# The first layer's opening reordered: shifts and low-rank input product of the second half ahead of the mixing of the first half, and a square root first of all on ScalarE

## The chip, the cores and the metric

The kernel runs on one core of one Trainium2 chip. The metric is the device time in microseconds (us) of one launch; the kernel before takes 772.1 us (median of 3 runs, 771.15 to 772.38). Five engines share the work: PE (TensorE, matrix products into PSUM), DVE (VectorE), ACT (ScalarE), POOL (GpSimd), and SP, which here only issues transfers. Each runs its own list of instructions strictly in the order written, and they wait for each other on semaphores.

## The reference

Four layers follow each other on x of shape 4 x 256 x 256: an RWKV block, a cross attention with an MLP, a second RWKV block and a second cross attention. The change touches only the opening of the first RWKV block, which computes, with `state` a few rows of the context:

```python
xa = _ln(x, ln1_w, ln1_b)
sx = jnp.concatenate([state[:, 1:2] - xa[:, :1], xa[:, :-1] - xa[:, 1:]], axis=1)
xxx = jnp.tanh((xa + sx * maa_x) @ maa_w1).reshape(b, l, 5, DM)
xxx = jnp.einsum('blfd,fde->blfe', xxx, maa_w2)
xm = xa[:, :, None] + sx[:, :, None] * (maa_stack + xxx)
xk, xw, xv, xr, xg = (xm[:, :, j] for j in range(5))
w = jnp.exp(-jnp.exp(time_decay + jnp.tanh(xw @ td_w1) @ td_w2)).reshape(b, l, h, s_)
r, k, v = (xr @ Wr.T), (xk @ Wk.T), (xv @ Wv.T)
g = jax.nn.silu(xg @ Wg.T)
```

After it come the recurrence over the 256 tokens with r, k, v and w, a group norm, the output product and the block's feed-forward part.

## The kernel before, in words

Channels lie on the 128 partitions in two chunks (c = 0, 1). The batch of 4 is cut into two halves (hf = 0, 1) of two sequences, so that one half is 512 columns wide, and a tile of one half is 128 x 1024. The opening of layer 0 passes through these steps, for each half:

- **The layer norm.** PE means (L479, L480), DVE centres (L1012), ACT squares (L1403) and copies the edge token (L1419), PE sums the squares to a variance (L487), ACT takes the root (L1407), DVE the reciprocal (L1016), PE spreads it over the tokens (L474), DVE scales (L1020), ACT applies weight and bias (L1412) into `xaP`. Both halves go through it in turn.
- **The shift.** DVE subtracts neighbouring tokens into `sx` (L1036) and forms `xa + sx * maa_x` in `xc` with two instructions, one for each chunk (L1041). It is the fourth and last stage of DVE's `layer_norm`.
- **The low-rank input product.** `maa1` (L512) on PE: two products over both chunks, eight matmul instructions in the trace (L468, L469). ACT takes the tanh into `sq` (L1430, `lora`).
- **The mixing.** Ten units (five mixes, two chunks): PE multiplies `sq` by `maa2` into one of four PSUM banks (L530, two instructions in the trace each), DVE adds the mix's vector and multiplies by `sx` into `xm` (L1052, called dx here), and after each pair POOL adds `xa` (L1708). From the fifth unit on, PE waits until DVE has emptied the bank.
- **The projections** (L540): td1, r, td2, k, v, g and the bonus product, which PE starts once all ten dx are done.

The order of all this is written out by hand. PE's `rwkv` (L660) runs both norms, `maa1` of half 0, two mixes (four units) of half 0, `maa1` of half 1, and then the other three mixes and the projections of half 0. DVE's `rwkv` (L1163) runs seven norm stages, the last being the shift of half 0, waits for `sel_ready`, takes the first mix of half 0, then the fourth norm stage of half 1 (the shift), and then the rest of half 0's mixing. The wait for `sel_ready` is there because the constants `sel` land in the place of `xm` and POOL copies them out (L1723). ACT's `rwkv` (L1482) waits for three early loads, runs its norm stages for both halves in turn, and then the tanh of half 0 and that of half 1. The mixing of half 1 goes beside the recurrence of half 0, much later. All loads of this layer are issued by SP at the start of the kernel. The second RWKV layer has an order of its own, in the `else` branches.

Of the kernel before, what the change touches and what calls it, by code (L numbers as in the profile page):

```python
# [33 lines left out]
ACT = mybir.ActivationFunctionType  # L34
# [87 lines left out]
def build(nc, d):  # L122
    ctx_stack = ExitStack()
    with ctx_stack:
        def sb(name, shape, dt=F32, stack=ctx_stack):
            return stack.enter_context(nc.sbuf_tensor(name, shape, dt))

        def sem(name):
            return ctx_stack.enter_context(nc.semaphore(name))
# [14 lines left out]
        tg = sb("tg", [P, 1])  # L144
# [86 lines left out]
        s = namedtuple("Signals", names)(*[sem(n) for n in names])  # L231
# [24 lines left out]
        def in_turn(one, other):  # L256
            for _ in one:
                yield
                next(other)
                yield  # L260

        def run(order, **stages):
            for name in order:
                next(stages[name])
# [4 lines left out]
        def W(name, kt, m, width=P):  # L269
            return wr[:, WOFF[name] + kt * (WSIZES[name] // CH) + m:][:, 0:width]  # L270
# [7 lines left out]
        def K(name, i=0, width=P):  # L278
            return con[:, COFF[name] + i * width:COFF[name] + (i + 1) * width]
# [8 lines left out]
        def acol(at, name, c=0, width=1):  # L288
            off = (A1OFF if at == 0 else A3OFF)[name]
            return av[at][:, off + c:off + c + width]  # L290
# [103 lines left out]
        def to_end(steps):  # L394

            for _ in steps:
                pass
# [65 lines left out]
        def _(pe):  # L463
            mm = nc.tensor.matmul

            def over_channels(bank, lhsT, rhs):

                mm(PS[:, bank, :], lhsT(0), rhs(0), start=True, stop=False)  # L468
                return mm(PS[:, bank, :], lhsT(1), rhs(1), start=False, stop=True)  # L469
# [26 lines left out]
            def layer_norm(ly, hf):  # L496

                l, B = NORMS * ly + hf, 4 * hf
                if ly == 0:
                    pe.wait_ge((s.ld_x0, s.ld_x1)[hf], 16)  # L500
                else:
                    pe.wait_ge(s.mlp_out, hf + 1)
                norm_mean(half(X, hf), PS[:, B, :])
                yield
                norm_variance(l, half(sq, hf), B + 1)
                yield
                if l == 0:
                    pe.wait_ge(s.ld_pick, 16)
                norm_spread(l, PS[:, B, :], rst[:, hf])
                yield  # L510

            def maa1(ly, hf):  # L512
                st, B = HALVES * ly + hf, 4 * hf
                if hf == 0:
                    pe.wait_ge(s.ld_w0a if ly == 0 else s.ld_w1, 16)
                pe.wait_ge(s.xin_ready, CH * (st + 1))
                for m in range(2):
                    last = over_channels(B + 2 + m, lambda kt: W("maa1", kt, m * P), lambda kt: xc[:, CH * hf + kt])
                last.then_inc(s.maa1_ready, 1)
# [140 lines left out]
            def rwkv(ly, begin):  # L660
                norm1, project = layer_norm(ly, 1), projections(ly, 0)
                if ly == 0:
                    pe.wait_ge(s.ld_mean, 16)
                    norm0 = layer_norm(ly, 0)
                    for stage in (norm0, norm1, norm0, norm1, norm0, norm1):
                        next(stage)


                if ly == 0:
                    maa1(ly, 0)  # L670
                    for stage in (project, project):
                        next(stage)
                else:

                    for stage in (norm1, project, norm1, project, project, norm1, project, project, project):
                        next(stage)
                maa1(ly, 1)
                to_end(project)
                second = projections(ly, 1)
                first, last = in_turn(finish(ly, 0), finish(ly, 1)), in_turn(finish(ly, 2), finish(ly, 3))  # L680
                recurrence(ly, 0, second, PE_PROJECT)
                to_end(second)
                recurrence(ly, 1, first, PE_FINISH)
                run(PE_END, first=first, last=last, begin=begin)
# [312 lines left out]
            for ly in range(2):  # L997

                begin = attention(ly)
                rwkv(ly, begin)  # L1000
                to_end(begin)
                if ly == 0:
                    mlp()
# [3 lines left out]
        def _(dve):  # L1007
# [14 lines left out]
            def layer_norm(ly, hf):  # L1022

                l, i, B = NORMS * ly + hf, SHIFTS * ly + hf, 4 * hf
                norm_centre(l, half(xc, hf), half(X, hf), PS[:, B, :])
                yield
                norm_inverse(l, rst[:, hf])
                yield
                norm_scale(l, half(xc, hf), PS[:, B, :])
                yield  # L1030
                if l == NORMS:
                    dve.wait_ge(s.ld_vec1, 16)

                dve.wait_ge(s.xa_ready, CH * (l + 1))
                xh = half(xaP, hf)
                v.tensor_tensor(tok(half(sx, hf)), xh[:, :, :, 0:SEQ], xh[:, :, :, 1:SEQ + 1], ALU.subtract)\  # L1036
                    .then_inc(s.sx_ready, 1)
                dve.wait_ge(s.sx_ready, i + 1)
                for c in range(CH):
                    n = CH * hf + c  # L1040
                    v.scalar_tensor_tensor(tok(xc[:, n:n + 1]), tok(sx[:, n:n + 1]), vcol(ly, "maa_x", c),  # L1041
                                           xaP[:, n:n + 1, :, 1:SEQ + 1], ALU.mult, ALU.add).then_inc(s.xin_ready, 1)
                yield
# [119 lines left out]
            def rwkv(ly, begin):  # L1163
                if ly == 0:
                    dve.wait_ge(s.ld_x0, 16)
                    dve.wait_ge(s.ld_x1, 16)
                    dve.wait_ge(s.ld_vec0, 16)
                norm1, project = layer_norm(ly, 1), projections(ly, 0)
                if ly == 0:
                    norm0 = layer_norm(ly, 0)  # L1170
                    for stage in (norm0, norm1, norm0, norm1, norm0, norm1, norm0):
                        next(stage)
                    dve.wait_ge(s.sel_ready, 1)
                    for stage in (project, norm1):
                        next(stage)
                else:
                    for stage in (norm1, project, norm1, project, project, norm1, project, project, norm1):
                        next(stage)
                to_end(project)
                second = projections(ly, 1)  # L1180
                first, last = in_turn(finish(ly, 0), finish(ly, 1)), in_turn(finish(ly, 2), finish(ly, 3))
                recurrence(ly, 0, second, DVE_PROJECT)
                to_end(second)
                recurrence(ly, 1, first, DVE_FINISH)
                if ly == 0:
                    dve.wait_ge(s.ld_av0, 16)
                    v.tensor_scalar(qb[:, :], acol(0, "q_b", 0, CH), 1.0 / HD, None, ALU.mult).then_inc(s.qb_ready, 1)
                run(DVE_END, first=first, last=last, begin=begin)
# [209 lines left out]
        def _(act):  # L1398
            a = nc.scalar.activation
# [27 lines left out]
            def lora(ly, hf):  # L1427
                st, B = HALVES * ly + hf, 4 * hf
                act.wait_ge(s.maa1_ready, st + 1)
                a(half(sq, hf), PS[:, B + 2:B + 4, :], ACT.Tanh).then_inc(s.th_ready, 1)  # L1430
# [50 lines left out]

            def rwkv(ly, begin):  # L1482
                if ly == 0:
                    act.wait_ge(s.ld_vec0, 16)
                    act.wait_ge(s.ld_edge, 16)
                    act.wait_ge(s.ld_pick, 16)
                norm1 = layer_norm(ly, 1)
                if ly == 0:
                    norm0 = layer_norm(ly, 0)
                    for stage in (norm0, norm1, norm0, norm1, norm0, norm1):  # L1490
                        next(stage)
                lora(ly, 0)
                to_end(norm1)
                lora(ly, 1)
                act.wait_ge(s.edges_ready, ly + 1)
                for hf in range(HALVES):
                    projections(ly, hf)
                first, last = in_turn(finish(ly, 0), finish(ly, 1)), in_turn(finish(ly, 2), finish(ly, 3))
                run(ACT_END, first=first, last=last, begin=begin)
# [455 lines left out]
```

## Time and profile before

| | |
|---|---|
| time, median of 3 runs | 772.1 us (771.15 to 772.38) |
| the profiled execution: its own time, its span | 771.07 us, 769.1 us |
| mean granted TensorE clock | 0.949 of full speed |
| PE busy | 665.0 us (86%) |
| DVE busy | 487.8 us (63%) |
| ACT busy | 314.9 us (41%) |
| POOL busy | 216.9 us (28%) |
| chain that ended last | PE 62%, DVE 28%, ACT 5%, issue 3%, DMA 1% |

The span runs from the first to the last instruction of the profiled execution; the 1.97 us between it and that execution's time lie around it. The chain is followed back from the last instruction: at each step to what released it, or to the instruction before it on its engine. A busy PE is not PE at its peak, since its clock is granted at one of two levels (1.2 and 2.4 GHz, shown as 0.50 and 1.00).

### The profile page before, as it was taken

What the parts mean: (1) busy time and instruction counts of PE and PEld (TensorE: products, weight loads), DVE (VectorE), ACT (ScalarE), POOL (GpSimd) and SP (SyncE); (2) the same over time, 40 slices, a digit from 0 to 9 for tenths busy, and PEclk for the clock granted to TensorE, in tenths of its full rate; (3) what the DMA queues carried; (4) which work ended last, traced back from release to release, by engine and by line L of the source; (5) the groups of instructions that cost most, each with busy time, mean ns of one, the idle gap of its engine ahead of it and who ended that gap; (6) DMA issues with size and microseconds to landing.
All of it is one profiled execution on the core that took longest, in us unless ns stands there. A gap on an engine that the chain in (4) does not pass through costs nothing.

```text
span 769.1 us, 9895 instructions
## 1 busy us (share of the span) xinstructions
PE 665.0 (86%) x3944; PEld 423.8 (55%) x3944; DVE 487.8 (63%) x649; ACT 314.9 (41%) x459; POOL 216.9 (28%) x247
## 2 busy tenths in 40 slices
PE   4599797778968999999889999798978789899986
PEld 2234445556845556666456775344445467667754
DVE  2534968986666776677514355449689856666753
ACT  2213042132415765656644443240420335486651
POOL 1140773432102222211113351406733320121100
PEclk9799998979988999999979999999989799999999
DMA  9600000000010000000000013000000000000000
GB/s 336 269 0 1 1 0 1 1 0 2 1 61 1 3 2 2 3 2 2 2 1 1 1 56 123 0 1 0 1 1 0 1 1 1 0 4 3 17 16 28
DMA packets 4693, 18.18 MB, mean 24 GB/s; under 512 B 1188, under 2 KB 2726, under 8 KB 3496
## 3 DMA queue, kind: packets, MB, share of 16 engines
q1 hardware_dynamic: 4648, 17.55, 6.1%
q8 instruction: 32, 0.52, 0.3%
q14 instruction: 13, 0.11, 0.0%
HBM read 16.24 MB, written 1.05 MB: 22 GB/s over the span
## 4 chain that ended last, share of the span: by engine, by line
PE 62%; DVE 28%; ACT 5%; issue 3%; DMA 1%; SPq 0%; POOL 0%; DVEq 0%
PE PS L613 6%; PE PS L468 6%; PE PS L845 5%; PE PS L469 5%; DVE mx L1278 4%; DVE PS L1082 4%; PE PS L859 4%; PE PS L801 3%; PE PS L826 3%; PE PS L725 2%; PE PS L530 2%; PE PS L716 2%; PE PS L878 2%; PE PS L735 2%; DVE xm L1052 2%
## 5 line engine op out<-in xcount | busy, mean ns | idle before, releaser
L1278 DVE TENSOR_REDUCE mx<-PS 128x2 f32<-128x1024 f32 (+1 forms) x96 | 117.1, 1220 | 49.1 <-PE PS L801 35.5
L1566 ACT ACTIVATE probs<-PS 128x1024 f32<-128x1024 f32 x96 | 98.0, 1021 | 59.9 <-PE PS L826 59.7
L1778 POOL CAST mxs<-mx 128x8 fp32r<-128x8 f32 x32 | 6.1, 191 | 202.8 <-DVE mx L1278 202.8
L1708 POOL TENSOR_TENSOR xm<-xm,xaP 128x1024 f32<-128x1024 f32 x20 | 45.2, 2271 | 31.0 <-DVE xm L1052 31.0
L845 PE MATMUL PS<-probs,vp 128*32 128x256 f32 x768 | 52.9, 395 | 0.0
L587 PE MATMUL PS<-vhi,sel 128*128 128x512 f32 x64 | 38.4, 601 | 16.3 <-DVE xc L1097 4.9
L826 PE MATMUL PS<-qst,kst 64*128 64x256 f32 x384 | 41.2, 292 | 9.9 <-ACT probs L1566 8.7
L1082 DVE TENSOR_TENSOR PS<-PS,kS 128x512 f32<-128x512 f32 x64 | 43.5, 685 | 9.4 <-PE PS L590 9.3
L826 PEld LDWEIGHTS PS<-qst,kst 64*128 64x128 f32 x384 | 33.9, 189 | 17.6 <-ACT probs L1566 12.7
L1716 POOL TENSOR_TENSOR sq<-sq,rr 128x512 f32<-128x512 f32 x16 | 20.4, 1276 | 81.9 <-DVE sq L1097 81.9
L468 PE MATMUL PS<-xm,wr 128*128 128x512 f32 x72 | 38.8, 621 | 5.4 <-DVE xm L1052 4.5
L801 PE MATMUL PS<-kst,qst 64*128 64x512 f32 x128 | 33.5, 518 | 9.6 <-DVE mx L1278 8.0
L530 PE MATMUL PS<-sq,wr 128*128 128x512 f32 x80 | 37.3, 603 | 1.1 <-ACT sq L1430 1.1
L469 PE MATMUL PS<-xm,wr 128*128 128x512 f32 x72 | 37.5, 603 | 0.0
L1052 DVE SCALAR_TENSOR_TENSOR xm<-PS,vec,sx 128x512 f32<-128x512 f32 x40 | 28.2, 738 | 14.2 <-PE PS L530 13.4
L613 PE MATMUL PS<-xm,wr 128*128 128x256 f32 x128 | 32.1, 411 | 2.9 <-DVE xm L1153 2.9
L1591 ACT ACTIVATE qst<-PS,con 128x512 fp32r<-128x512 f32 x32 | 22.0, 686 | 27.9 <-PE PS L786 26.5
L1800 POOL TENSOR_TENSOR hid_parts<-aug,hid_parts 128x512 fp32r<-128x512 f32 x16 | 20.5, 1281 | 43.6 <-DVE hid_parts L1345 31.5
L587 PEld LDWEIGHTS PS<-vhi,sel 128*128 128x128 f32 x64 | 12.9, 201 | 35.9 <-issue 8.7
L859 PE MATMUL PS<-On,wa 128*128 128x256 f32 x128 | 32.4, 391 | 0.0
L613 PEld LDWEIGHTS PS<-xm,wr 128*128 128x128 f32 x128 | 25.9, 207 | 11.7 <-DVE xm L1153 8.0
L801 PEld LDWEIGHTS PS<-kst,qst 64*128 64x128 f32 x128 | 12.6, 191 | 31.7 <-issue 17.4
(214 smaller groups left out, 1528.3 us busy)
## 6 DMA issues: line engine op xcount, KB each, us to landing
wa<-in_wa SPq DMA_DIRECT2D x1, 3328.0 KB, 23.5
wr<-in_w SPq DMA_DIRECT2D x3, 1024.0 KB, 4.9
xm<-in_sel SPq DMA_DIRECT2D x1, 1536.0 KB, 10.4
wr<-in_w SPq DMA_DIRECT2D x1, 1280.0 KB, 13.1
wa<-in_wa SPq DMA_DIRECT2D x1, 1280.0 KB, 7.7
wr<-in_w SPq DMA_DIRECT2D x1, 1152.0 KB, 5.2
X<-in_x SPq DMA_DIRECT2D x2, 512.0 KB, 5.3
C<-in_ctx SPq DMA_DIRECT2D x1, 1024.0 KB, 16.4
```

The lines of the kernel that those rows point to most:

```text
L468: mm(PS[:, bank, :], lhsT(0), rhs(0), start=True, stop=False)
L469: return mm(PS[:, bank, :], lhsT(1), rhs(1), start=False, stop=True)
L530: mm(PS[:, B + i % 4, :], wr[:, WOFF["maa2"] + j * DIM + c * P:][:, 0:P], sq[:, CH * hf + j // 4], start=True, stop=True).then_inc(s.mix_r ...
L587: mm(PS[:, bank, :], R("spread", j), vhi[:, n], start=True, stop=False)
L613: last = mm(PS[:, bank, c * SEQ:(c + 1) * SEQ], W(name, kt, c * P), src[:, kt], start=kt == 0, stop=kt == CH - 1)
L801: last = mm(PS[:, 2 + e, :], qst[rows, G % SLOTS, t, qt * P:(qt + 1) * P], kst[rows, G % SLOTS, t, :], start=True, stop=True)
L826: last = mm(PS[:, e, i * SEQ:(i + 1) * SEQ], kst[rows, G % SLOTS, t, kt * P:(kt + 1) * P], qst[rows, G % SLOTS, t, :], start=True, stop=True)
L845: last = mm(PS[32 * h:32 * h + 32, 4, (G % 2) * SEQ:(G % 2 + 1) * SEQ], vp[:, place, block + kt, head * VW:head * VW + 32], probs[:, G % 2 ...
L859: last = mm(PS[:, bank, 0:SEQ], A("o", og, DIM, c * P, P), On[:, og], start=og == 0, stop=og == GROUPS - 1)
L1082: v.tensor_tensor(PS[:, bank, :], PS[:, bank, :], kS[:, CH * hf + u // S], ALU.mult).then_inc(s.a_ready, 1)
L1278: v.tensor_reduce(out, got, AX_X, ALU.max).then_inc(s.max_ready, 1)
L1566: a(probs[:, G % 2, kk, t].rearrange("p e i q -> p e (i q)"), PS[:, 0:2, :], ACT.Exp)\
```

## The change

On PE and DVE, in layer 0 only, `maa1` and the shift of half 1 stand ahead of all mixing of half 0. On ACT a square root of one column of the constants, written to `tg` (which nothing reads until a tanh of the last layer has overwritten it), stands ahead of everything, behind a wait for the first load.

```diff
@@ PE, rwkv
                 if ly == 0:
                     maa1(ly, 0)
-                    for stage in (project, project):
-                        next(stage)
+                    maa1(ly, 1)
                 else:
 
                     for stage in (norm1, project, norm1, project, project, norm1, project, project, project):
                         next(stage)
-                maa1(ly, 1)
+                    maa1(ly, 1)
                 to_end(project)
@@ DVE, rwkv
                 if ly == 0:
                     norm0 = layer_norm(ly, 0)
-                    for stage in (norm0, norm1, norm0, norm1, norm0, norm1, norm0):
+                    for stage in (norm0, norm1, norm0, norm1, norm0, norm1, norm0, norm1):
                         next(stage)
                     dve.wait_ge(s.sel_ready, 1)
-                    for stage in (project, norm1):
-                        next(stage)
@@ ACT, rwkv
                 if ly == 0:
+                    act.wait_ge(s.ld_mean, 16)
+                    a(tg[:, :], K("mean", 0, 1), ACT.Sqrt)
                     act.wait_ge(s.ld_vec0, 16)
```

## Rows read from the trace of the kernel before

**Rows 1.** Chain of waits, 0 to 52 us: start us, us, what.
```profile
1.18 4.87 DMA X<-in_x
...
15.38 1.28 ACT L1407
...
18.18 2.84 PE PS L474 x16
...
22.26 1.15 DVE sx L1036
...
23.43 1.43 DVE xc L1041 x2
...
24.99 2.05 PE PS L468 x2
...
30.91 1.03 ACT sq L1430
...
31.99 2.00 PE PS L530 x4
...
34.01 0.75 DVE xm L1052
34.76 1.14 DVE sx L1036
...
35.93 3.21 DVE xc L1041 x2
...
50.78 1.10 PE PS L468 x2
```
**Rows 2.** Timeline of PE, 24 to 58 us: start us, us, engine, line, op, tiles.
```profile
29.85 1.02 PE L469 MATMUL PS<-xc,wr 128*128 128x512 f32 x2
31.99 3.70 PE L530 MATMUL PS<-sq,wr 128*128 128x512 f32 x8 [1.11 <-ACT sq L1430]
39.18 1.62 PE L468 MATMUL PS<-xc,wr 128*128 128x512 f32 x2 [3.50 <-DVE xc L1041]
...
44.42 5.31 PE L530 MATMUL PS<-sq,wr 128*128 128x512 f32 x12
...
57.72 1.02 PE L468 MATMUL PS<-xm,wr 128*128 128x512 f32 x2
58.58 1.02 PE L469 MATMUL PS<-xm,wr 128*128 128x512 f32 x2
```
**Rows 3.** Half-microsecond windows, PE: window, length, busy (x), PEclk, DMA share, GB/s.
```profile
29.00:29.50 0.50, 0.50 (x2) 0.56 0.50 213
...
32.50:33.00 0.50, 0.50 (x3) 1.00 0.00 0
...
43.00:43.50 0.50, 0.50 (x2) 0.91 0.00 0
```
**Rows 4.** Timeline of ACT, the norm of both halves, and later in the block.
```profile
11.40 1.28 ACT L1403 ACT_TABLE_LOAD   x1 [11.40 <-DVE xc L1012]
...
14.22 1.06 ACT L1403 ACTIVATE sq<-xc 128x1024 f32<-128x1024 f32 x1 [0.37 <-DVE xc L1012]
...
16.68 0.62 ACT L1407 ACTIVATE rst<-PS,con 128x128 f32<-128x128 f32 x2
...
128.66 0.73 ACT L1462 ACTIVATE rst<-PS,con 128x64 f32<-128x64 f32 x2 [1.14 <-PE PS L628]
147.39 0.63 ACT L1403 ACTIVATE sq<-xc 128x512 f32<-128x512 f32 x1 [18.00 <-DVE xc L1012]
```
**Rows 5.** DVE by line, 30 to 60 us and all: ns min/median/max, first and last start.
```profile
L1052 DVE SCALAR_TENSOR_TENSOR xm<-PS,vec,sx x10: 735/750/752, 33.2 to 49.8; 128x512 f32<-128x512 f32 x10
...
L1041 DVE SCALAR_TENSOR_TENSOR xc<-sx,vec,xaP x8: 740/750/2540, 23.4 to 489.4; 128x512 f32<-128x512 f32 x8
```
**Rows 6.** Timeline of POOL, the mixing of half 0.
```profile
34.84 3.07 POOL L1708 TENSOR_TENSOR xm<-xm,xaP 128x1024 f32<-128x1024 f32 x1 [15.80 <-DVE xm L1052]
...
47.17 6.43 POOL L1708 TENSOR_TENSOR xm<-xm,xaP 128x1024 f32<-128x1024 f32 x3 [4.47 <-DVE xm L1052]
```

## The prediction

> **What bounds the kernel now.** I read the page first: PE holds most of the chain that ended last, but the shares are means over 769 us, and the change lies in the first 51. So I took the chain of waits of that stretch [rows 1]. It shows the opening as one thread passed from engine to engine: the load of X, ACT's table load, the spread of the reciprocals on PE, DVE's shift of half 0, PE's `maa1` of half 0, ACT's tanh, four matmul instructions of mixing, one dx, the shift of half 1 on DVE, PE again, and at 50.78 us the first projection. From there on PE issues the projections without a gap. Then the timeline of PE [rows 2], which shows what PE does while the thread is elsewhere: it stands idle 1.11 us before 31.99 and 3.50 us before 39.18. Then the granted clock in half-microsecond windows [rows 3], because PE's rate depends on it. Then ACT [rows 4] for the table loads, and DVE and POOL [rows 5, 6] for what the moved work meets.
>
> The quantity to forecast is how much earlier than 50.78 us the first projection starts. Everything behind it (projections, recurrence, and all other layers) hangs on it and on nothing of fixed time: the loads of the start have ended by 32.5 us, since the share of DMA is zero from there [rows 3].
>
> **The change part by part.**
>
> *The square root on ACT.* Before, ACT's first instruction is a Square, and the table load for it begins only once its data are there, at 11.40; the Sqrt at 16.68 then needs another load, from 15.38 to 16.66, which is on the chain [rows 1, 4]. Is a Square possible with the Sqrt's table? Later in the block the Sqrt at 128.66 is followed by a Square at 147.39 and these are neighbours on ACT, with no load between [rows 4]. So with a Sqrt first, one table serves both. The load at 11.40 also goes, but this brings nothing of its own: the Square of half 1 starts at 14.22 as soon as DVE has centred, and the Sqrt stands behind it on ACT. What is late next is that Square, which ends at 15.28, with a short copy of the edge token behind it up to where the load began, 15.38. The Sqrt starts there instead of at 16.68: 1.30 us gained.
> The new instruction needs a load of 1.28 us and some 0.3 to 0.6 us for itself (a Sqrt pair takes 0.62 [rows 4]). It waits only for the first load SP issues, which is ahead of X, and X is there at 6.05 [rows 1]; so it is done by 8 us, and ACT has nothing else until DVE's first centring, 11.40. If that cover failed, the cost would be at most those 1.9 us; it cannot be below nothing beyond the load already counted. I take 0.
> The Trainium skill prices a switch of table higher: in "ScalarE: Activation LUTs", section "What ACT_TABLE_LOAD costs", it gives about 1.28 us for the load and 1.38 us more for a drain. By that the term would be 2.66 and the result 1.4 us earlier; in the trace the Sqrt begins 0.02 us after the load ends, so this sum keeps the row.
>
> *The shift of half 1 goes ahead.* DVE finishes `xc` of half 0 at 24.86 (23.43 and 1.43) and then does nothing until a dx at 33.2 [rows 1, 5]. Now the subtraction (1.15 us, as half 0's) and the two products (1.43 us) follow at once: 2.58 us, so about 27.4, or 26.1 with the 1.30 us above. PE is in `maa1` of half 0 until 30.7 (29.4). It covers the shift with some 3 us left; without cover these 2.58 us would be on the path. Beside this POOL is idle (it had been so for 15.80 us at 34.84), whereas before it added the first mix during the shift of half 1, and the two products took 3.21 instead of 1.43 us [rows 1, 6].
>
> *`maa1` of half 1 goes ahead.* PE's work is the same: 8 matmul instructions for each `maa1` and 20 for the mixing. Its full-clock step is 0.43 us (from 57.72 to 58.58 two instructions [rows 2]). Set against that, the thread before has three losses:
> (a) the last two instructions of `maa1` of half 0 begin at 29.85, so the next could begin at 30.71; mixing begins at 31.99. 1.28 us, during which ACT takes the tanh (1.03 us). Now 3.44 us of `maa1` of half 1 lie over the tanh.
> (b) four units of mixing, 8 instructions from 31.99, would end at 35.43; PE goes on at 39.18: 3.75 us, the wait for dx and shift of half 1.
> (c) the 8 instructions of `maa1` of half 1 run from 39.18 to 44.42, 5.24 us, where the full clock takes 3.44: 1.80 us. The granted clock had dropped and is back at about 43.05 (the window from 43.00 has 0.91 [rows 3]). With no idle time before it, PE comes warm from `maa1` of half 0.
> Sum of the three: 6.83 us.
> Checked the other way: 30.71, plus 28 steps of 0.43 (12.04), plus the tail from the end of the last step to the first projection (44.42 and 12 steps make 49.58, so 1.20 to 50.78), is 43.95; and 50.78 less that is 6.83.
>
> *What the mixing meets now.* All ten units run in one piece. PE takes 0.86 us for a unit, a dx 0.75 [rows 5], so four banks suffice and PE sets the pace. The pairs of dx are done about 35.8, 37.5, 39.3, 41.0 and 42.7, and POOL's add takes 2.15 us (three in 6.43 [rows 6]); one after the other they end about 38.0, 40.2, 42.4, 44.6 and 46.8. The projections need the first add at 42.9, the second at 44.6, the third (k) some 6.9 us behind the first (57.72 less 50.78 [rows 1, 2]), at 49.8, and the others later. Each is there by at least 4 us. The wait for `sel_ready` stays where it was for dx and delays nothing.
>
> *The clock in `maa1` of half 0.* It starts 1.30 us earlier, at half clock, and the clock's rise may not come along. Before, the rise came at about 29.44 (the window from 29.00 has 0.56 [rows 3]), 4.45 us behind the start at 24.99; for half 1 about 3.87 us behind 39.18. Ends: a rise as soon as 3.87 us after the start gains 0.29 us; a rise at the old moment, 29.44, leaves 1.30 us more of half clock and loses 0.65. Nearest is the row of the same stage with the idle time before it unchanged, which is zero change; I take a little towards the loss, 0.2. On the other side the spread at 18.18 (2.84 us for 16) may see more of the full clock when it comes earlier; that is worth 0 to 0.4, and I take 0.
>
> Sum: 1.30 + 6.83 - 0.2 = 7.93 us. The first projection starts at about 42.85. The profiled execution took 771.07; that gives 763.1 for it. The median of the runs is 1.03 us higher, so the predicted median is 764.2 us.
>
> **The rivals.**
>
> *Square brings its own table.* The load placed for the Square may be chosen without regard to the table that is there. Then the loads at 11.40 and 15.38 stay, and only 6.83 us are gained: 765.3. For it: the first Square did load a table that the Sqrt could not use [rows 4]. Against it: the Squares behind a Sqrt later in the same rows.
>
> *POOL's adds stretch the dx (the slower side).* The adds now lie beside eight of ten dx without pause. An instruction of DVE took 2.54 us instead of 0.75 beside an add, and that add 3.07 instead of 2.15 [rows 5, 6]. If each of eight dx took 2.54 us, DVE would set the pace and lose 8 times (2.54 - 0.86) = 13.4 us against a gain of 7.9: 5.5 us slower, 777.6. It decides against the change from a dx of 0.86 + 7.9 / 8 = 1.85 us on. Against it: the slow instruction was an L1041, which reads two tiles of SBUF, while a dx reads one from PSUM; and the ten dx, the last four of them during adds from 47.17 on, all lie between 735 and 752 ns.
> The Trainium skill has a rule for this, in "SBUF — State Buffer", section "Who interferes with whom": a DVE instruction with two inputs in SBUF and a GpSimd instruction that reads SBUF shut each other out for a whole instruction, one with a single SBUF input does not. By that rule the dx keep their time, and the trace agrees with both halves of it: 2540 against at most 752 ns.
>
> *The gain is given back.* Something not moved, a load or another engine, would set the first projection or the recurrence, and the time stays 772.1. Against it: DMA is quiet from 32.5 us, and POOL's adds have 4 us of slack. I see no such place.
>
> **How the numbers follow.** Forecast 0.84, the table rival 0.08, the slower side 0.04, no change 0.04. What a measurement can tell from no change is 0.2%, 1.5 us; forecast and table rival are both beyond it: faster 0.92, same 0.04, slower 0.04. Range: upwards from the table rival, 765.3, with the rest of the clock's loss (0.45) and the scatter of the runs, up to 1 us: 766.8. Downwards from 764.2, with the clock's gain (0.5 against the value taken), the spread (0.4) and that scatter: 762.3. That leaves out the slow side and no change, 0.08, and some of the tails.
>
> **What would show it.** In the profile after: a table load and a Sqrt on ACT before 8 us, none at 11 or 15 us; DVE's shift of half 1 right behind `xc` of half 0 with two products of 0.75 us; PE without idle time from the start of `maa1` of half 0 to the last unit of mixing, at full clock from its rise on; dx still at 0.75 us; the first projection between 42.2 and 43.6. The prediction would be wrong if a table load stood in front of a Square, if PE waited for dx inside the mixing, if the clock fell again before the projections, or if the same stages behind the first projection took longer than before.

## The result, and the profile after

The changed kernel takes 761.96 us (median of 4 runs, 761.25 to 763.03) against 771.79 us for the kernel before in the same measurement; the ratio is 0.9875, with a 95% interval of 0.9852 to 0.9898. It is 9.8 us faster where 7.9 were forecast, and the time lies 0.3 us below the stated range. The profiled execution took 762.05 us, its span 760.1 us. One execution of all that follow, of the kernel with the root alone, took 2134.83 us, for a reason that no run shows; nothing below rests on it.

The chain of waits of the opening, in the changed kernel's profile (start us, us, what; DVE's and POOL's line numbers are one lower than before, ACT's three):

```profile
14.35 0.26 ACT rst L1404
...
15.73 1.15 PE PS L474 x8
...
18.16 1.53 ACT xaP L1409 x2
...
19.71 1.24 DVE sx L1035
...
20.97 1.43 DVE xc L1040 x2
...
22.53 2.05 PE PS L468 x2
...
31.11 0.86 PE PS L469 x2
31.97 8.60 PE PS L530 x20
40.57 0.02 issue
40.59 0.76 DVE xm L1051
...
41.60 1.10 PE PS L468 x2
```

From 22.53 to the last unit of mixing the chain now stays on PE: both input products and all twenty instructions of mixing (L530 x20) follow each other, where [rows 1] went to ACT and back, and then to DVE and back. The first projection starts at 41.60 instead of 50.78 us, 9.18 us earlier. Behind it 718.50 us are left to the end of the span, against 718.32 before (769.1 less 50.78): nothing is given back there.

The 9.18 us fall into two parts. From the start of the first input product to the first projection it takes 19.07 us instead of 25.79: 6.72, where the prediction had 6.63 (6.83 less 0.2). The start of that product itself comes at 22.53 instead of 24.99: 2.46, where the prediction had 1.30. The first part is as worked out; the second is not.

ACT's timeline of the changed kernel shows the other end of it, to set beside [rows 4]:

```profile
0.73 1.28 ACT L1482 ACT_TABLE_LOAD   x1 [0.73 <-PEq L1946]
2.61 0.20 ACT L1482 ACTIVATE tg<-con 128x1 f32<-128x1 f32 x1 [0.59 <-DMA con<-in_con]
...
13.20 1.06 ACT L1400 ACTIVATE sq<-xc 128x1024 f32<-128x1024 f32 x1 [0.49 <-DVE xc L1011]
14.16 0.19 ACT L1416 ACTIVATE xaP<-edge 128x4 f32<-128x4 f32 x1
14.25 0.35 ACT L1404 ACTIVATE rst<-PS,con 128x128 f32<-128x128 f32 x1
```

One table load at 0.73 us serves the new root, the Squares and the roots of the variance; the two later ones are gone. The root of the variance starts at 14.25 instead of 16.68: 2.43 us.

### The profile page after: what moved, and what is told of

Same layout as the page of the kernel before. It is cut to its first block, busy times and chain, and to the rows that moved or that the text cites. A ratio compares the mean times of both kernels' runs of the same rounds, so it can differ in the third digit from the quotient of the medians.

```text
span 760.1 us, 9895 instructions
## 1 busy us (share of the span) xinstructions
PE 660.9 (87%) x3944; PEld 422.4 (56%) x3944; DVE 486.3 (64%) x649; ACT 313.7 (41%) x459; POOL 216.0 (28%) x247
## 4 chain that ended last, share of the span: by engine, by line
PE 62%; DVE 28%; ACT 5%; issue 3%; DMA 1%; SPq 0%; POOL 0%; DVEq 0%
PE PS L613 6%; PE PS L468 5%; PE PS L844 5%; PE PS L469 5%; DVE mx L1275 4%; DVE PS L1081 4%; PE PS L858 4%; PE PS L800 3%; PE PS L825 3%; PE PS L530 3%; PE PS L724 2%; PE PS L715 2%; PE PS L877 2%; PE PS L734 2%; DVE xm L1051 2%
## 5 line engine op out<-in xcount | busy, mean ns | idle before, releaser
L825 PEld LDWEIGHTS PS<-qst,kst 64*128 64x128 f32 x384 | 33.9, 189 | 17.7 <-ACT probs L1565 12.7
L530 PE MATMUL PS<-sq,wr 128*128 128x512 f32 x80 | 37.1, 602 | 0.0
L1400 ACT ACTIVATE sq<-xc 128x512 f32<-128x512 f32 (+1 forms) x12 | 9.2, 767 | 56.2 <-DVE xc L1011 56.2
## 6 DMA issues: line engine op xcount, KB each, us to landing
xm<-in_sel SPq DMA_DIRECT2D x1, 1536.0 KB, 10.5
```

The lines of the kernel that those rows point to most:

```text
L530: mm(PS[:, B + i % 4, :], wr[:, WOFF["maa2"] + j * DIM + c * P:][:, 0:P], sq[:, CH * hf + j // 4], start=True, stop=True).then_inc(s.mix_r ...
L825: last = mm(PS[:, e, i * SEQ:(i + 1) * SEQ], kst[rows, G % SLOTS, t, kt * P:(kt + 1) * P], qst[rows, G % SLOTS, t, :], start=True, stop=True)
```

## The experiments

### The changed kernel again, and each part alone

**The changed kernel once more.**

> The changed kernel once more, for its time in more rounds and for a second profile. Theory A: the square root is worth 1.3 us and the order 6.8 us, and what the changed kernel's profile shows beyond that (its first means ran 1.0 us shorter, since PE's clock rose 2.3 us sooner in them) is chance of the one execution. Then the first projection of this profile starts anywhere from 41.3 to 43.2 us, and the gain over the kernel before comes out at 8 to 9 us (762.8 to 763.8 us). Theory B: the shorter means belong to the change. Then the first projection starts at 41.6 us again (41.4 to 41.8), the means of both halves end at 11.9 us again, and the gain is 9 to 10 us.

761.82 us, the kernel before beside it 771.61; ratio 0.9866 (0.9838 to 0.9895). The first means end even earlier in this profile (DVE centres half 1 at 11.32 us), the root of the variance starts at 13.63 and the first projection at 40.74, outside the bounds of both theories. A gain of 9.8 us stays, so it was no chance of the one execution, but neither is the end of the means at 11.9 us a constant of the changed kernel.

**The order without the root.** The two lines of the root taken out of the changed kernel:

```diff
-                    act.wait_ge(s.ld_mean, 16)
-                    a(tg[:, :], K("mean", 0, 1), ACT.Sqrt)
```

> The new order without the square root. Theory A: 6.8 us under the kernel before (about 765.0 us), that is 1.3 us over the changed kernel; two table loads on ScalarE at 11 and 15 us. Theory B (the square root is worth the 2.4 us by which the root of the variance started earlier): 2.4 us over the changed kernel, and the means of both halves end at 12.9 us as in the kernel before. Theory C (the order is worth more than its terms, by the clock behind it): within 0.5 us of the changed kernel.

764.64 us: 7.0 under the kernel before, as the terms say, and 2.8 over the changed kernel, nearer to theory B's 2.4 than to theory A's 1.3. The means end at 12.7 us.

**The root without the order.** The same two lines added to the kernel before.

> The square root with the old order. Theory A: 1.3 us under the kernel before (about 770.5 us), with one table load at 0.7 us and none at 11 or 15. Theory B: 2.4 us under it (769.4 us), and the first means end at 11.9 us. Theory C: 1.3 us or less. In this kernel PE's wait of about 3.5 us in the mixing stays, and the clock should fall again behind it.

768.77 us: 2.8 under the kernel before. The clock falls again behind the wait in the mixing, as expected (the second input product takes 5.24 us again, 37.34 to 42.58), and the first projection starts at 48.94 us, in this one profile only 1.84 earlier than before. So the two parts add up (7.0 and 2.8 make 9.8), and the root is worth 2.8 us with either order. What theory B says of its worth is near; its reason, the end of the means at 11.9 us, misses, since they end at 12.3 here.

**DVE's part of the order alone.**

```diff
@@ changed kernel without the root, PE
                     maa1(ly, 0)
-                    maa1(ly, 1)
+                    for stage in (project, project):
+                        next(stage)
                 else:
...
-                    maa1(ly, 1)
+                maa1(ly, 1)
```

> Only the vector engine's part: the shift of half 1 early, PE's order and ScalarE as before. By the terms of the sum the tanh stays uncovered (1.28 us), but the wait for the shift (3.75 us) and the slow clock behind it (1.80 us) go: 5.55 us under the kernel before, about 766.2 us, with the second input product at 35.4 us and at full clock. If the slow clock did not come from that wait, only 3.75 us are gained: 768.0 us.

PE's timeline in this kernel:

```profile
31.96 3.70 PE L530 MATMUL PS<-sq,wr 128*128 128x512 f32 x8 [1.11 <-ACT sq L1428]
35.50 1.02 PE L468 MATMUL PS<-xc,wr 128*128 128x512 f32 x2
...
38.93 5.31 PE L530 MATMUL PS<-sq,wr 128*128 128x512 f32 x12
45.30 1.10 PE L468 MATMUL PS<-xm,wr 128*128 128x512 f32 x2 [1.05 <-DVE xm L1052]
```

The second input product starts at 35.50 and runs to 38.93 at full clock, 3.43 us against 5.24 in [rows 2]; the wait of 1.11 us for the tanh stays. The first projection at 45.30 is 5.48 us earlier than before; 5.55 were worked out. The granted clock is 1.00 from 35.50 to 38.93, where before it was 0.56 from 39.2 to 43.0. So the slow clock did come from the wait. The time, 767.78 us, is another matter: the median lies near the 768.0 of a slow clock with another cause, but the runs of this kernel lie between 761.89 and 772.27, too far apart to confirm 766.2 or 768.0, and the profiled execution lost 2.8 us behind the first projection (721.1 us to the end instead of 718.3).

### Where the root's 2.8 us come from

The sum had 1.3 us for the root, the load in front of the root of the variance. The surplus could be PE's clock in the first means, or something else on the way. That the means run at two clock levels is inferred: in the changed kernel their first steps take 0.85 us and their last 0.43, while the granted clock in the rows reads 1.00 throughout them.

**Filling PE's idle time in front of the means.** Eight small products ahead of the first means, results unused:

```diff
+            def keep_warm(n):
+                for _ in range(n):
+                    mm(PS[:, 7, 0:P], K("mean"), K("mean"), start=True, stop=True)
...
                     pe.wait_ge(s.ld_mean, 16)
+                    keep_warm(8)
```

> The changed kernel with eight small products of the constants with themselves on PE, results unused, between the first load and the arrival of X, so that the first means meet a PE that has already been working. The runs so far put the square root at 2.8 us and not at 1.3, with either order, and the surplus of 1.5 us has to be found. Theory A: the surplus is PE's clock in the first means. Then the means run in 3.5 to 4.6 us here, this kernel takes 0.5 to 1.5 us less than the changed one, and the square root is worth only 1.3 to 1.6 us beside the same filling (next kernel). Theory B: the surplus lies elsewhere on the way (ScalarE's order, the spread): the means are shorter here too, but the square root is still worth 2.8 us.

**The same filling without the root.**

> The same filling and the new order, without the square root. Theory A: 1.3 to 1.6 us slower than the kernel with both. Theory B: 2.8 us slower. Both: the means at the same speed as in the kernel with both.

762.32 us with the root and 765.25 without: 2.9 us apart, as theory B has it. The means are fast in both (4.2 and 3.6 us). This alone does not rule out theory A: the runs scatter from 761.32 to 763.55 and from 762.75 to 766.39, and in the two profiles the first projections lie only 1.61 us apart (41.73 and 43.34). The first kernel gains nothing on the changed one either. The means do end earlier (10.5 us), but PE's timeline shows what follows:

```profile
2.71 3.78 PE L662 MATMUL PS<-con 128*128 128x128 f32 x16 [2.71 <-DMA con<-in_con]
...
14.32 3.65 PE L474 MATMUL PS<-rst,con 128*128 128x128 f32 x16 [0.76 <-DVE rst L1020]
```

The spread takes 3.65 us, since the granted clock stands at 0.50 from 14.50 to 17.50 us; in the changed kernel it took 2.02 at 1.00. In the second kernel DVE centres half 1 at 9.68 us, and yet the root of the variance starts only at 14.37, 4.69 us later. In the kernel before these two lay 3.71 us apart. ACT's timeline of the second kernel shows what had become longer:

```profile
9.58 1.28 ACT L1405 ACT_TABLE_LOAD   x1 [9.58 <-DVE xc L1016]
...
10.88 1.06 ACT L1405 ACTIVATE sq<-xc 128x1024 f32<-128x1024 f32 x1
...
11.94 1.04 ACT L1405 ACTIVATE sq<-xc 128x1024 f32<-128x1024 f32 x1
...
13.08 1.28 ACT L1409 ACT_TABLE_LOAD   x1
14.37 0.63 ACT L1409 ACTIVATE rst<-PS,con 128x128 f32<-128x128 f32 x2
```

The Square of half 1 does not wait for DVE, which is done at 10.90; it waits for ACT, which has the first load and the Square of half 0 to do first.

**A Square first, instead of a root**, in the kernel before.

> The kernel before, with a Square instead of a Sqrt first of all on ScalarE: the load at 11.4 us goes, the one in front of the Sqrt at 15.4 us stays. Theory A: no gain (within 0.5 us of the kernel before), since the load of the Sqrt stays on the chain. Theory C: any early instruction of ScalarE brings the surplus of 1.5 us with it, and this kernel is 1.5 us faster than the kernel before.

771.23 us against 772.1; ratio 0.9994 (0.9984 to 1.0004). Taking away the first load alone gains nothing that can be told from no change (0.9 us between the medians, where theory A had at most 0.5), and theory C falls, if narrowly: its 1.5 us would be a ratio of 0.9981. In its profile half 1 is centred late (12.79 us), so the second load starts where it did.

**What the chain shows when the centrings lie closer together.** In the profile of the kernel with DVE's part alone half 1 is centred 2.49 us behind half 0, in the kernel before 2.89. The chain of waits there:

```profile
11.80 1.28 ACT L1401
...
13.10 1.06 ACT sq L1401
14.15 0.10 ACT xaP L1417
14.25 1.02 ACT sq L1401
15.28 0.10 ACT xaP L1417
...
15.38 1.28 ACT L1405
...
16.68 0.38 ACT rst L1405
```

Here the chain runs through the first load as well: load, Square of half 0, copy, Square of half 1, copy, second load, root, one behind the other on ACT, starting from the centring of half 0. In [rows 4] the Square of half 1 had waited 0.37 us for DVE, and the chain came from there. So the first load had just 0.37 us of slack there, and about none here. This became theory D, and three runs were made for it beside one on the filling.

**The root late.** Still one load instead of two, but at the place of the first:

```diff
@@ ACT, norm_square; the two lines at the start of rwkv are out
                 act.wait_ge(s.centred, l + 1)
+                if l == 0:
+                    act.wait_ge(s.ld_mean, 16)
+                    a(tg[:, :], K("mean", 0, 1), ACT.Sqrt)
                 a(square, cen, ACT.Square).then_inc(s.squared, 1)
```

> The changed kernel, with its square root moved behind ScalarE's first wait for a centred tile: one table load instead of two, but at about 11.4 us and not at 0.7. Theory D: the load at 11.4 us had almost no slack before (the Square of half 1 stood 0.37 us behind the work queued by it) and is on the path whenever the first means end early; then this kernel's root of the variance cannot start before about 15.1 us (11.4, a load, 0.2 for the root, two Squares of 1.06, copies), where the changed kernel's starts at 13.6 to 14.6, and the kernel is 0.5 to 1.4 us slower than the changed one and 1.3 us faster than the order alone. Theory A (the first load was free): within 0.3 us of the changed kernel.

763.62 us: 1.75 over the changed kernel and 1.6 under the order alone, both measured beside it; theory D had 0.5 to 1.4 and 1.3. ACT's timeline of this kernel:

```profile
11.62 1.28 ACT L1402 ACT_TABLE_LOAD   x1 [11.62 <-DVE xc L1011]
12.91 0.20 ACT L1402 ACTIVATE tg<-con 128x1 f32<-128x1 f32 x1
13.02 1.04 ACT L1403 ACTIVATE sq<-xc 128x1024 f32<-128x1024 f32 x1
...
14.06 1.04 ACT L1403 ACTIVATE sq<-xc 128x1024 f32<-128x1024 f32 x1
...
15.11 0.35 ACT L1407 ACTIVATE rst<-PS,con 128x128 f32<-128x128 f32 x1
```

No instruction waits for DVE any more behind the load: the queue of ACT alone sets the root at 15.11 us, where theory D put it. But this profile does not put the 1.75 us on the load: half 1 is centred late in it, at 12.77, so that with the root early it would have started at about 15.08 (2.31 behind the centring, as below). What sets it apart from the changed kernel's profiles is this later centring (11.3 to 12.3 there), and 9.19 us instead of 8.28 from the root to the first input product, with a spread of 3.01 us whose clock is 0.50 from 15.25 on. That moving the load costs time is measured; by which of these ways is not.

**The changed kernel beside it.**

> The changed kernel again, beside the one with the late root: about 762 us; root of the variance between 13.6 and 14.7 us (theory D), its start following the end of the first means by 2.4 us.

761.87 us, with runs from 759.35 to 767.16; the root at 14.60, 2.31 us after DVE starts to centre half 1 (12.29).

**The order without the root, again.**

> The new order without the square root again, for its time and a second profile: about 764.7 us. Theory D: the root of the variance starts between 16.2 and 16.7 us however early the first means end, since two loads and two Squares follow the first centring at about 10.1 us. Theory A: it starts 3.7 us after the centring of half 1 begins, also where that is early.

765.22 us, 3.35 over the changed kernel beside it. DVE centres half 1 at 11.97 us, early this time, and it does not help:

```profile
11.18 1.28 ACT L1400 ACT_TABLE_LOAD   x1 [11.18 <-DVE xc L1011]
12.47 1.06 ACT L1400 ACTIVATE sq<-xc 128x1024 f32<-128x1024 f32 x1
...
13.53 1.04 ACT L1400 ACTIVATE sq<-xc 128x1024 f32<-128x1024 f32 x1
...
14.67 1.28 ACT L1404 ACT_TABLE_LOAD   x1
15.97 0.63 ACT L1404 ACTIVATE rst<-PS,con 128x128 f32<-128x128 f32 x2
```

The root starts 4.00 us after that centring, not 3.7 as theory A has it, and somewhat below theory D's 16.2, because half 0 was centred 0.2 us earlier here than the 10.1 of theory D.

All profiles with one of the two orders and no filling, in one table (us, each from the timelines of PE, DVE and ACT):

| kernel | root first | first mean starts | half 0 centred | half 1 centred | root of the variance | first input product | mean to product |
|---|---|---|---|---|---|---|---|
| before | no | 6.19 | 10.08 | 12.97 | 16.68 | 24.99 | 18.80 |
| order alone | no | 6.15 | 10.04 | 12.70 | 16.41 | 24.94 | 18.79 |
| order alone, again | no | 5.97 | 9.86 | 11.97 | 15.97 | 25.18 | 19.21 |
| DVE's part alone | no | 6.60 | 10.48 | 12.97 | 16.68 | 25.36 | 18.76 |
| changed | yes | 6.32 | 10.21 | 11.94 | 14.25 | 22.53 | 16.21 |
| changed, again | yes | 6.17 | 9.70 | 11.32 | 13.63 | 21.91 | 15.74 |
| changed, third | yes | 6.27 | 10.15 | 12.29 | 14.60 | 22.88 | 16.61 |
| root alone | yes | 6.32 | 10.20 | 12.27 | 14.58 | 22.86 | 16.54 |

(Centred stands for the start of DVE's centring.) With the root first, it follows the centring of half 1 by 2.31 us in every row, and what the means gain goes through. Without it, the root follows by 3.71 us where half 1 is centred late, and where it is centred early it stays 6.11 us behind half 0: in the order alone, again (9.86 to 15.97), and in the filled kernel without the root (8.26 to 14.37), though half 1 comes 2.11 us behind half 0 in the one and 1.42 in the other. That is the queue of theory D.

The means of the last column are 16.28 and 18.89: 2.6 us. Of these 2.1 lie between the centring of half 0 and the root, and 0.4 between the root and the product. Of the 2.8 to 3.4 us between the medians some 0.2 to 0.7 are not placed by these profiles.

One thing stays open. With the root first, half 1 is centred 1.6 to 2.1 us behind half 0 in all four rows, without it 2.1 to 2.9; the kernels with a Square first (2.68), the root late (2.55) and the second filling alone, below (1.92), fall into the same two ranges. Whether the early root has a hand in this, or each profile caught its execution by chance, no run separates. It matters for the sum: with means as late as before, the two loads cost 1.40 us (3.71 less 2.31), hardly more than was forecast.

### A faster version

**Both fillings**: eight products ahead of the means and sixteen between the spread and the first input product, in the changed kernel.

> The changed kernel with the filling in front of the means and sixteen more such products between the spread and the input product of half 0, where PE stood idle for 4.8 us. If the clock then stays up, the slow start of the input product (16 steps in 9.0 to 9.3 us instead of 6.9) goes: 2.0 to 2.4 us under the kernel with the front filling alone, about 758.5 us. If the clock falls none the less, no gain or, where the filling outlasts the wait, up to 1 us lost.

759.24 us; ratio to the kernel before 0.9819 (0.9795 to 0.9843), the lowest of all kernels here, and 3.1 us under the kernel with the front filling alone, where 2.0 to 2.4 were expected. PE's timeline:

```profile
17.85 3.79 PE L662 MATMUL PS<-con 128*128 128x128 f32 x32
22.05 1.10 PE L468 MATMUL PS<-xc,wr 128*128 128x512 f32 x2 [0.41 <-DVE xc L1046]
...
28.99 8.75 PE L530 MATMUL PS<-sq,wr 128*128 128x512 f32 x20
```

Both input products take 6.94 us (22.05 to 28.99) instead of 9.28 in the changed kernel: they now run at full clock from the first step, and the first projection starts at 38.78.

**The second filling alone.**

> The changed kernel with the sixteen small products in the gap before the input product of half 0 only. If the gap's clock is all that the two fillings gained together (759.2 us), this one reaches 759 to 760 us too; the front filling alone gained nothing (762.3 us). If the front filling was needed to have the clock up, it stays at 762 us.

In the opening it does the same: 22.69 to 29.64, 6.95 us, and the first projection at 39.43. But the time is 761.66 us (ratio 0.9857, 0.983 to 0.9884), no clear gain on the changed kernel. Its profiled execution, at 766.42 us 4.8 above its median, lost it later, and windows of PE show where (window, length, busy, granted clock, DMA share, GB/s); first this kernel:

```profile
212.00:246.00 34.00, 26.98 (x109) 0.65 0.01 3
...
650.00:665.00 15.00, 12.58 (x60) 0.77 0.00 1
```

and the changed kernel's third profile, at 759.35 us 2.5 below its median, in stretches at about the same places of the program:

```profile
214.70:248.70 34.00, 27.17 (x146) 0.80 0.01 1
...
650.00:665.00 15.00, 12.23 (x87) 1.00 0.01 2
```

The granted clock there, far from the filling, is 0.65 against 0.80 and 0.77 against 1.00. From the first projection to the end it took 725.1 us in the one and 715.2 in the other. Whether the second filling without the first is worth its 2 us in the median, these runs leave open.

## Why the prediction missed

**The order: right.** Covering the tanh (1.28), the wait for the shift (3.75) and the slow clock behind it (1.80) were to make 6.83 us. The order alone measured 7.0 and 6.6 us, the order on top of the root 6.95, and DVE's part alone moved the first projection by 5.48 where (b) and (c) gave 5.55. That the clock would not fall again, and that DVE's shift would be done under the first input product, came as worked out.

**The mixing in one piece: right.** DVE and POOL by line in the changed kernel's profile, 30 to 50 us (ns min/median/max):

```profile
L1051 DVE SCALAR_TENSOR_TENSOR xm<-PS,vec,sx x10: 750/751/752, 32.9 to 40.6; 128x512 f32<-128x512 f32 x10
```
```profile
L1707 POOL TENSOR_TENSOR xm<-xm,xaP x5: 2169/2177/2178, 34.6 to 43.1; 128x1024 f32<-128x1024 f32 x5
```

The dx keep 0.75 us beside adds that follow each other without pause from 34.6 us on, and the adds their 2.17. The rival on the slower side had needed 1.85. The rule of the Trainium skill named there ("SBUF — State Buffer", section "Who interferes with whom") holds here.

**The root: the step that failed.** The prediction said of the first table load: "The load at 11.40 also goes, but this brings nothing of its own: the Square of half 1 starts at 14.22 as soon as DVE has centred". That was read off one execution, in which the means had ended late, and even there the slack was 0.37 us [rows 4]. The term was mis-sized: 1.30 us forecast, 2.8 measured between the medians with either order, and 3.4 when the order alone was measured again. With two loads, ACT's own queue from the end of the centring of half 0 to the root takes 4.79 us (11.18 to 15.97 and 9.58 to 14.37), and that is a floor for the root, however early the means end. With none, the end of the means sets it. So two loads cost 1.40 us in an execution with late means and 2.38 in the earliest one (4.69 in the filled kernel without root, less 2.31). For the changed kernel an estimate from the table: put 6.11 us behind the centring of half 0, the root would start 1.7 to 2.2 us later in its rows than it did.

Within the same term, the spread of the reciprocals: the prediction gave it 0 to 0.4 us for running earlier and took 0. It took 2.02 us with the root first, and 2.83, 3.04 and 3.63 in the kernel before and the two profiles of the order alone, in which the granted clock falls to 0.50 before the spread has ended. From the root to the first input product this makes 8.28 us in all four rows with the root first, and 8.31 to 9.21 in those without it: 0.4 in the mean, where nothing was counted. What is left of the 2.8, and why the means tended to be shorter with an early root, stays open.

The drain that the Trainium skill adds to a table load ("ScalarE: Activation LUTs", section "What ACT_TABLE_LOAD costs", about 1.38 us) did not make the surplus: in the profiles with loads, the next instruction starts 0.01 to 0.02 us after them (14.67 and 1.28 make 15.95, the root starts at 15.97). The price of one load was right; the count of those on the path was not.

**From the profile to the median: the second part of the miss.** The prediction added 1.03 us, the distance between the profiled execution of before and the median of its runs. The changed kernel's profiled execution lies 0.09 above its median. Of the 2.2 us between 764.2 and 761.96 some 1.1 come from here, and 1.1 from the opening (1.16 from the root, the rest cancels). What made the profiled execution of before faster than its median no run shows. By medians alone the gain of 9.83 us is 1.9 over the forecast: 1.5 from the root, and 0.4 from the order (7.0 against 6.83 less 0.2).

**The clock in the first input product: not decided by one profile.** The two input products took 9.28, 9.04 and 9.48 us in the three profiles of the changed kernel, and 8.92 and 9.87 in the two without the root, against 6.88 at full clock; the 0.2 us taken for an earlier start do not show in that scatter.

## What to carry to other kernels

A wait's slack in one profile is not the slack of the kernel: where it is a few tenths of a us and the engine that ends it takes a different time in each execution (here half 1 was centred between 11.3 and 13.0 us), what stands behind it must be summed as a queue of its own and compared, before it is priced at nothing. A table load that stands right behind the first data was better taken here by a dummy instruction that needs none of them, and the function to choose was the one whose table serves the others too: a Sqrt first gained 2.8 us, a Square first nothing that can be told. Work that an engine can do ahead of another's answer is worth the idle time and also the slow clock after it, and both are read from the same rows.

## What was not expected of the hardware

In the changed kernel the table load of ScalarE's first instruction does not wait for that instruction's data: it ran at 0.73 us, the Sqrt itself at 2.61 when its input had landed. In the kernel before, and with the root late, the first load did stand behind the wait for DVE (11.40 and 11.62); what makes the difference no run shows.

What a filling gains in one place can be lost in the next: with the first filling the means ran faster, and the spread behind them at the lower level of the clock (0.50), 3.65 us instead of 2.02, and the time did not improve.

The granted clock in stretches far from any edit differs between executions by enough to move the time by several us: 725.1 against 715.2 us for the same work behind the first projection, in executions 4.8 us above and 2.5 below their kernels' medians, at a mean granted clock of 0.944 and 0.957 over the span.
